# Expert stage of a two-layer mixture: rank-1 rows before rank-2 rows, units of 256 rows, resident weights

## The edit

- Every list is split by rank: 8 lists of rank 1 and 8 of rank 2. All rank-1 units run first (71), then all rank-2 units (71), each of 256 rows. GpSimd still issues one scatter for 128 rows, two a unit.
- A rank-1 row carries the mean and the standard deviation of the token. The expert stage rebuilds the residual from them and the normalised row, adds it to the weighted result, and the scatter writes the row without addition. Rank-2 scatters add, as before. Between the two families GpSimd waits for all scatters once; waits between experts are gone, and so are the stores of the residual in the routing stage.
- All experts' weights are loaded once, late in the routing stage, into memory that the activations of the finished chunks held. W1 is split once. In the expert stage the unit's expert is read into a register on TensorE, ScalarE and VectorE, and addresses of weights are computed from it. ScalarE copies the high part, VectorE the low part, and rows are split straight from PSUM.
- Sixteen result buffers of 256 rows take the place of eight of 512.
- In the routing stage one addition moves from GpSimd to VectorE, the rank counts are kept for 16 lists, and the tables of units are computed in fewer steps over 128 partitions.

The diff, cut to its core:

```diff
-PADS = CT
+UT = 2
+UROWS = UT * P
...
+W_COL, ID_COL, SD_COL, MEAN_COL = P, P + 1, P + 2, P + 3
+LISTS = 2 * EXPERTS
 PADROW = EXPERTS * CAP
-UNITS = 2 * TOKENS // CT + EXPERTS - 1
+PAD_GROUPS = 2 * EXPERTS
+FAMILY = PADROW + EXPERTS * PADS
+FAM_UNITS = TOKENS // UROWS + EXPERTS - 1
+UNITS = 2 * FAM_UNITS
 LOG_MAX = float(np.log(100.0))
...
+def run_families(eng, unroll, depth, reach, step):
+    def known(s):
+        return lambda lag: Unit(unroll, None, s - lag) if 0 <= s - lag < UNITS else None
+    def steady(first, last):
+        rounds = (last - first) // unroll
+        with eng.Fori(0, rounds) as i:
+            for k in range(unroll):
+                step(lambda lag: Unit(unroll, i, first + k - lag))
+        return first + rounds * unroll
+    for s in range(depth):
+        step(known(s))
+    done = steady(depth, FAM_UNITS)
+    for s in range(done, FAM_UNITS + reach):
+        step(known(s))
+    done = steady(FAM_UNITS + reach, UNITS)
+    for s in range(done, UNITS + reach):
+        step(known(s))
 def wait(eng, sem, value, alone=False):
...
     early_sems.close()
+    W_TILES = EXPERTS * FB
+    w2_all = xres[:, 0:W_TILES, :]
+    w1_raw = xres[:, W_TILES:2 * W_TILES, :].rearrange("p (e f) c -> p e (f c)", e=EXPERTS)
+    w1_top = xres[:, 2 * W_TILES:3 * W_TILES, :].rearrange("p t c -> p (t c)")
+    w1_rest = xres[:, W_TILES:2 * W_TILES, :].rearrange("p t c -> p (t c)")
     with ExitStack() as tmp:
...
-    sp.wait_ge(tables, 1)
-    with sp.Fori(0, EXPERTS) as e:
-        first = sp.value_load(pad_row[0:1, bass.ds(e, 1)], min_val=0, max_val=PADROW - PADS)
-        sp.dma_start(lists[bass.ds(first, PADS), :], c_pads).then_inc(pads, 16)
-    sp.wait_ge(pads, 16 * EXPERTS)
+    sp.dma_start(b2_all[:, :], B2.rearrange("e c -> (e c)").partition_broadcast(P)).then_inc(experts_loaded, 16)
+    sp.wait_ge(s["v_ready"], 2 * W_TILES // CHUNK)
+    for half in range(2):
+        of = slice(EXPERTS // 2 * half, EXPERTS // 2 * half + EXPERTS // 2)
+        sp.dma_start(w1_raw[:, of, :], W1[of, :, :].rearrange("e c f -> c e f")).then_inc(experts_loaded, 16)
+        sp.dma_start(w2_all[:, FB * of.start:FB * of.stop, :],
+                     W2[of, :, :].rearrange("e (f p) c -> p (e f) c", p=P)).then_inc(experts_loaded, 16)
+    sp.wait_ge(r_step, 1)
+    for family in range(2):
+        with sp.Fori(0, EXPERTS) as e:
+            first = sp.value_load(pad_row[0:1, bass.ds(e + EXPERTS * family, 1)], min_val=0, max_val=2 * FAMILY - PADS)
+            sp.dma_start(lists[bass.ds(first, PADS), :], c_pads[bass.ds(e * PADS, PADS), :]).then_inc(pads, 16)
+    sp.wait_ge(pads, 16 * LISTS)
...
+    nc.scalar.activation(listed[t.slot(4)][:, :, :, MEAN_COL], mv5[a][:, :, 0:1].to_broadcast([P, CHUNK, 2]),
+                         ACT.Copy).then_inc(s["v_ready"], 1)
...
+    if t := at(LAG["xab"]):
+        freed(dve, s["x_done"], t, 4)
+        nc.vector.tensor_tensor(xab[t.slot(4)][:, :, :], xa[t.slot(2)][:, :, :], here(t), ALU.add).then_inc(s["xab_ready"], 1)
...
     wait(dve, s["r5_ready"], t.count(1, 1))
+    nc.vector.reciprocal(listed[t.slot(4)][:, :, :, SD_COL],
+                         r5[a][:, :].rearrange("p (j o) -> p j o", o=1).to_broadcast([P, CHUNK, 2]))
...
+        then(nc.vector.tensor_tensor(of_unit[:, 0:2], at_row[:, :], const("family"), ALU.add))
+        dve.wait_ge(units_turned, 1)
+        for table, k in ((unit_row, 0), (unit_expert, 2)):
+            nc.vector.tensor_copy(table[:, :].rearrange("p (k u) -> p k u", k=2),
+                                  b_g[0:1, P * k:P * k + 2 * P].rearrange("p (k u) -> p k u", k=2)[:, :, 0:FAM_UNITS]).then_inc(tables, 1)
+        dve.wait_ge(experts_loaded, 16 * 5)
+        dve.wait_ge(s["v_ready"], CHUNKS)
+        nc.vector.tensor_scalar(w1_top.bitcast(I32), w1_rest.bitcast(I32), -4096, None, ALU.bitwise_and).then_inc(experts_split, 1)
+        dve.wait_ge(experts_split, 1)
+        nc.vector.tensor_tensor(w1_rest, w1_rest, w1_top, ALU.subtract)
     @block.gpsimd
     def _(pool):
         def step(at):
-            if t := at(LAG["xab"]):
-                wait(pool, s["xa_ready"], t.count(1, 1), alone=True)
-                freed(pool, s["x_done"], t, 4)
-                nc.gpsimd.tensor_tensor(xab[t.slot(4)][:, :, :], xa[t.slot(2)][:, :, :], here(t), ALU.add).then_inc(s["xab_ready"], 1)
             if t := at(LAG["scatter"]):
                 wait(pool, s["slot_ready"], t.count(1, 1), alone=True)
...
-    YW = 8
...
+    YW = 16
+    rowsin = buf("rowsin", 8, [P, UT, ROW])
...
-    rows_loaded = [sem(f"c_rows_loaded{i}") for i in range(4)]
-    w_loaded = [sem(f"c_weights_loaded{i}") for i in range(4)]
-    added = [sem(f"c_added{i}") for i in range(2)]
-    ADDED = 16 * CHUNK
+    rows_loaded = [sem(f"c_rows_loaded{i}") for i in range(8)]
+    added = [sem(f"c_added{i}") for i in range(4)]
+    ADDED = 16 * UT
     TURN, FC1, FC2 = range(3)
-    DEPTH, UNROLL = 2 * YW + 2, 2 * YW
+    DEPTH, UNROLL = YW + 2, YW
+    b_x, b_h = banks[2][:, 0:UROWS], [bank[:, 0:UROWS] for bank in fc1_banks]
...
+        return eng.value_load(unit_expert[0:1, bass.ds(t.count(), 1)], min_val=0, max_val=EXPERTS - 1)
     with nc.Block() as block:
         @block.sync
                 t = at(0)
                 if not t:
                     return
-                a = t.slot(2)
-                first = sp.value_load(unit_row[0:1, bass.ds(t.count(), 1)], min_val=0, max_val=PADROW)
-                freed(sp, s["x_turned"], t, 4)
-                freed(sp, s["ids_ready"], t, 4)
-                sp.dma_start(rowsin[t.slot(4)][:, :, :], lists[bass.ds(first, CT), :].rearrange("(p j) c -> p j c", j=CHUNK)).then_inc(rows_loaded[t.slot(4)], 16)
-                e = sp.value_load(unit_expert[0:1, bass.ds(t.count(), 1)], min_val=0, max_val=EXPERTS - 1)
-                freed(sp, s["fc1_done"], t, 4, FB)
-                sp.dma_start(w1e[t.slot(4)][:, :], W1[e]).then_inc(w_loaded[t.slot(4)], 16)
-                freed(sp, s["h_ready"], t, 4, FB)
-                sp.dma_start(b1e[t.slot(4)][:, :], b1_all[:, bass.ds(e * FB, FB)]).then_inc(w_loaded[t.slot(4)], 16)
-                freed(sp, s["fc2_done"], t, 4)
-                sp.dma_start(w2e[t.slot(4)][:, :, :], W2[e].rearrange("(f p) c -> p f c", p=P)).then_inc(w_loaded[t.slot(4)], 16)
-                freed(sp, s["ys_ready"], t, 4)
-                sp.dma_start(b2e[t.slot(4)][:, :], B2[e].partition_broadcast(P)).then_inc(w_loaded[t.slot(4)], 16)
-            run_steps(sp, UNITS, UNROLL, DEPTH, step)
+                first = sp.value_load(unit_row[0:1, bass.ds(t.count(), 1)], min_val=0, max_val=2 * FAMILY - UROWS)
+                freed(sp, s["x_turned"], t, 8)
+                freed(sp, s["ids_ready"], t, 8)
+                freed(sp, s["yw_ready"], t, 8)
+                sp.dma_start(rowsin[t.slot(8)][:, :, :],
...
     @block.tensor
     def _(pe):
         def step(at):
             if t := at(TURN):
-                a = t.slot(2)
-                wait(pe, rows_loaded[t.slot(4)], (t.group(4) + 1) * 16)
-                freed(pe, s["xT_ready"], t, 1)
-                for j in range(CHUNK):
-                    mm = nc.tensor.transpose(b_x[:, P * j:P * j + P], rowsin[t.slot(4)][:, j, 0:P], ident)
+                wait(pe, rows_loaded[t.slot(8)], (t.group(8) + 1) * 16)
+                freed(pe, s["x_split"], t, 1)
+                for j in range(UT):
+                    mm = nc.tensor.transpose(b_x[:, P * j:P * j + P], rowsin[t.slot(8)][:, j, 0:P], ident)
                 mm.then_inc(s["x_turned"], 1)
             if t := at(FC1):
                 a = t.slot(2)
+                wait(pe, s["hi_ready"], t.count(1, 1))
+                wait(pe, s["lo_ready"], t.count(1, 1))
                 wait(pe, s["x_split"], t.count(1, 1))
-                wait(pe, w_loaded[t.slot(4)], (t.group(4) + 1) * 64)
                 for f in range(FB):
                     wait(pe, s["h_ready"], t.count(FB, f + 1 - FB))
-                    block_of = slice(P * f, P * f + P)
-                    nc.tensor.matmul(fc1_banks[f], w_hi[a][:, block_of], x_hi[a][:, :], start=True, stop=False)
-                    nc.tensor.matmul(fc1_banks[f], w_hi[a][:, block_of], x_lo[a][:, :], start=False, stop=False)
-                    nc.tensor.matmul(fc1_banks[f], w_lo[a][:, block_of], x_hi[a][:, :],
-                                     start=False, stop=True).then_inc(s["fc1_done"], 1)
+                    mine = slice(P * f, P * f + P)
+                    nc.tensor.matmul(b_h[f], w_hi[a][:, mine], x_hi[a][:, :], start=True, stop=False)
+                    nc.tensor.matmul(b_h[f], w_hi[a][:, mine], x_lo[a][:, :], start=False, stop=False)
+                    nc.tensor.matmul(b_h[f], w_lo[a][:, mine], x_hi[a][:, :], start=False, stop=True).then_inc(s["fc1_done"], 1)
             if t := at(FC2):
                 a = t.slot(2)
+                e = expert_of(pe, t)
                 wait(pe, s["h_ready"], t.count(FB, FB))
                 freed(pe, s["ys_ready"], t, 2)
```

(138 more changed lines are left out.)

134 lines of the change are left out of this document (51 added, 83 removed).

## What the kernel has to compute

```python
x = shifted_window_attention_and_mlp(x)        # block 1
x = x + decay_mix_and_mlp(ln(x))               # block 2: decayed sums over the images, then an MLP
# block 3, 16384 tokens of 128 channels, 8 experts, 2 of them for each token
v = (x - mean(x)) / sqrt(var(x) + 1e-5)
p = softmax(v @ Wg)                            # [tokens, 8]
w, expert = top_k(p, 2)                        # best is rank 1, second is rank 2
w = w / (sum(w) + 1e-6)
y = 0
for k in range(2):
    h = gelu(v @ W1[expert[:, k]] + b1[expert[:, k]])     # 128 -> 512
    y += w[:, k] * (h @ W2[expert[:, k]] + b2[expert[:, k]])   # 512 -> 128
out = x + y
```

## Baseline

| what | value |
|---|---|
| median of the timed runs | 2052.14 us (2048.56 to 2056.67) |
| the profiled execution: own time, span | 2047.37 us, 2045.6 us |
| busy share of the span: TensorE, VectorE, ScalarE, GpSimd | 86%, 70%, 61%, 72% |
| busy in 1500 to 1600 us: TensorE, VectorE, ScalarE, GpSimd | 100.00, 64.87, 49.14, 78.41 us |
| busy in 1900 to 2000 us: TensorE, VectorE, ScalarE, GpSimd | 60.93, 34.26, 25.74, 80.66 us |
| DMA share in 1500 to 1600 us, and in 1900 to 2000 us | 0.83, 0.55 |
| GELU of the expert stage, 128x512 | 690 ns each |
| VectorE waiting for a free result buffer in the expert stage | 109.9 us, 37 times |

### Profiler output for the unedited kernel

How to read it: one execution, slowest core, us unless ns; L and a number is a source line. 1 busy time by engine, 2 the same in 40 slices (tenths; PEclk the granted TensorE clock), 3 DMA queues, 4 the chain that set the end, 5 groups by cost and what they waited for, 6 DMA issues and landing times. The chain is left out here.

```text
span 2045.6 us, 55689 instructions
## 1 busy us (share of the span) xinstructions
PE 1756.8 (86%) x16591; PEld 1387.2 (68%) x16591; DVE 1438.0 (70%) x4926; ACT 1245.9 (61%) x2732; POOL 1470.7 (72%) x1756
## 2 busy tenths in 40 slices
PE   1999999999999799994999888890899999888840
PEld 1677777777767699983666665660799988778740
DVE  4688888888888499985898878873566655555520
ACT  0688888888888555544888777771445444444310
POOL 2588888888888387772377566676387778788786
PEclk9999999999999799996999888995899999999975
DMA  2000000000000000000122111123788878777743
GB/s 76 18 14 14 13 13 14 13 14 13 14 14 8 1 1 0 0 0 3 41 66 64 52 56 52 56 69 88 168 160 162 158 148 152 141 134 146 134 41 28
DMA packets 170441, 120.85 MB, mean 59 GB/s; under 512 B 29530, under 2 KB 147362, under 8 KB 170146
## 3 DMA queue, kind: packets, MB, share of 16 engines
q1 hardware_dynamic: 118524, 81.88, 14.7%
q0 software_dynamic: 49088, 35.69, 12.8%
q10 hardware_dynamic: 2678, 1.54, 0.3%
HBM read 74.79 MB, written 46.76 MB: 59 GB/s over the span
## 5 line engine op out<-in xcount | busy, mean ns | idle before, releaser
L1580 POOL DMA_INDIRECT out_dram<-c_yw,c_ids x284 | 463.0, 1630 | 154.3 <-DMA out_dram<-c_yw,c_ids 63.5
L1414 POOL DMA_INDIRECT lists<-b_listed,b_slots x256 | 249.6, 975 | 140.8 <-DVE b_slots L1284 69.4
L1512 ACT ACTIVATE c_xT<-s_bank 128x512 f32<-128x512 f32 x71 | 42.5, 598 | 239.2 <-PE s_bank L1479 239.2
L800 POOL TENSOR_TENSOR qm<-qkT,qmask 128x256 f32<-128x256 f32 x256 | 160.6, 627 | 23.0 <-ACT qkT L688 23.0
L1047 PE MATMUL s_bank<-b_xT,wT 128*128 128x512 f32 x256 | 140.4, 658 | 26.1 <-ACT b_xT L1146 20.9
L764 DVE TENSOR_TENSOR prob<-s_bank,bias_tab 128x1024 f32<-128x1024 f32 x128 | 155.5, 1215 | 0.8 <-PE s_bank L623 0.8
L654 PE MATMUL s_bank<-qm,km 64*128 64x256 f32 x1024 | 146.8, 406 | 0.0
L594 PE MATMUL bank<-vx,prob 128*64 128x18 f32 x4096 | 143.4, 213 | 0.0
L707 ACT ACTIVATE root<-s_bank 128x1024 bf16<-128x1024 f32 x128 | 131.0, 1024 | 19.0 <-PE s_bank L654 12.1
L594 PEld LDWEIGHTS bank<-vx,prob 128*64 128x64 f32 x4096 | 130.6, 139 | 16.2 <-issue 1.2
L784 POOL TENSOR_SCALAR o_hat<-o_p,mv,rstd 128x128 f32<-128x128 f32 x128 | 101.5, 793 | 55.2 <-ACT rstd L679 55.1
(11 more groups left out here) (255 smaller groups left out, 4907.5 us busy)
## 6 DMA issues: line engine op xcount, KB each, us to landing
c_rowsin<-lists SPq DMA_DIRECT2D x71, 260.0 KB, 3.3
c_w1e<-in_L_ffn_W_dram SPq DMA_DIRECT2D x71, 256.0 KB
c_w2e<-in_L_ffn_W_dram SPq DMA_DIRECT2D x71, 256.0 KB
c_b2e<-in_L_ffn_b_dram SPq DMA_DIRECT2D x71, 64.0 KB
out_dram<-c_yw,c_ids POOLq DMA_INDIRECT x284
lists<-b_listed,b_slots POOLq DMA_INDIRECT x256, 2.4
x_in<-in_x_dram SPq DMA_DIRECT2D x48, 64.0 KB
out_dram<-xres SPq DMA_DIRECT2D x48, 64.0 KB
```

Source lines behind the costliest of these rows:

```text
L800: nc.gpsimd.tensor_tensor(qm[a][:, w, :, :], qkT[a][:, NWIN * w:NWIN * w + NWIN].rearrange("p (o n) -> p o n", o=1).to_broadcast([P, 4, NW ...
L1414: pool.indirect_dma_start(lists, bass.IndirectOffsetOnAxis(ap=slots[t.slot(4)][:, 2 * j + k:2 * j + k + 1], axis=0), listed[t.slot(4)][:, ...
L1580: pool.indirect_dma_start(out, bass.IndirectOffsetOnAxis(ap=ids[t.slot(2 * YW)][:, j:j + 1], axis=0), yw[t.slot(YW)][:, j, :], None, compu ...
```

## On the chip

The edit saved 3.1% of the run time.

The changed kernel took 1990.51 us (median of four runs, 1988.1 to 1993.83) against 2054.4 us of the kernel before on the same chip: ratio 0.9692, 95% interval 0.9661 to 0.9722, so faster. The profiled spans are 1986.3 and 2045.6 us, 59.3 us apart.

The account below looks back on a forecast made before the run. GpSimd's scatters were taken to bound the expert stage, TensorE its rank-1 half after the change: 270 + 277 + about 8 us gives 555 in place of 592; with an earlier start and routing savings, about 42 us less: 2010 us, range 1962 to 2066.

Parts of the forecast that it names:

- 592 - 555: Expert stage: 592 us before, from first accumulating scatter to end of span; 555 us forecast after, from both rank halves and landing.
- GpSimd sets the pace of the kernel before: Expert stage before: TensorE, at 6.78 us a unit, runs ahead until result buffers are full, then GpSimd's scatters set the pace.
- In rank 1 the pace passes to TensorE, 71 x 3.8 = 270 us: Expert stage, rank-1 half: plain scatters cost GpSimd about 2.6 us a unit, so TensorE paces at 3.8 us, 270 us in all.
- the 0.4 us above half a unit: Rank-1 units: 3.8 us over 3.4 us, for weight loads not halved, hand-offs twice as often and expert register reads.
- The 1.15 us taken for a register read: Cost of reading the expert into a register, taken from 1.15 us between two issues on the DMA queue.
- A rank-2 unit still 3.9 us, 277 us: Expert stage, rank-2 half: scatters still accumulate, GpSimd needs 3.9 us a unit of 256 rows, 71 units take 277 us.
- 548 us of the 592 us: Expert stage before: 284 accumulating scatters at 1.63 us plus gaps of about 0.30 us fill 548 of 592 us.
- The first scatter 10 us earlier, a landing of 8 us: Expert stage: resident weights and smaller first unit start output scatters about 10 us earlier; a landing adds about 8 us.
- The addition moved to VectorE may give 5 us back: Routing stage: moving the addition to VectorE may save 5 us.
- The strongest way to the other side: Expert stage: exposed register reads and address work make TensorE's units 4.5 us, 142 take 639 us, ending near 2090; slower: 0.20.

## Looking back

### Why the prediction was right, and which terms were off

The prediction was 2010 us with a range of 1962 to 2066, 42 us less; measured were 1990.51 us, 64 us less (59.3 us between the profiled executions). The direction and the range held, the size was a third short. Its terms do not add up to its 42 us either: 592 - 555 is 37 us, with the 10 us of an earlier start 47, and with the 5 us of the routing stage 52.

The main cause of the gain is that GpSimd, whose scatters into the output pace the expert stage, stopped losing time between and inside its accumulating scatters. It is not that half of the scatters became plain. Three parts carry it:

- Waits for landed scatters: in the kernel before, gaps above the normal 0.30 us between output scatters add up to 35.5 us, of which 26.9 us are waits at a change of expert and at the two last units, which hold only padding: there a row may add to a token that the unit before is still adding to. With these alone taken out of the kernel before, by output blocks that never meet, the gaps fell to 9.2 us, the kernel took 2020.46 us, 30.4 us less than the kernel before beside it, and the time from the first output scatter to the last (the stretch) 558.6 us after 584.6. Another 6.2 us, at the second and third unit, are waits that the change removes too and no run took out.
- Scatters lengthened by VectorE: an undisturbed accumulating scatter takes 1.55 us, and the time above that (the excess) adds up to 22.1 us before and 4.8 us after. With those waits taken out, the weight split left out and the rows split from PSUM besides, the excess fell from 22.3 to 5.7 us, the stretch from 558.6 to 539.9 us, and the kernel took 2007.71 us. With the weight traffic alone left out of the kernel before, the excess stayed at 23.4 us and the kernel gained 8.9 us, so the traffic is a small part.
- The earlier start: the idle time before GpSimd's first output scatter fell from 32.61 to 22.16 us. No run isolates it.

Against this, rank-1 units took 270.8 us where 142 accumulating scatters at 1.55 + 0.30 us would take 263 us. From the stretches: 584.6 - 536.5 = 48.1 us, and 11.2 us of earlier start, are the 59.3 us between the spans.

Point by point:

- "GpSimd sets the pace of the kernel before": right. Taking out its waits alone moved the kernel by 30 us.
- "In rank 1 the pace passes to TensorE, 71 x 3.8 = 270 us": that the pace leaves GpSimd was right, it waits 131.1 us for VectorE's results there. The size was met, 270.8 us or 3.81 us a unit, but by luck, as the reasons given for the 0.4 us above half a unit (weight loads, hand-offs, register reads) were wrong. TensorE repeats a rank-2 unit, with the same register read and computed addresses, in 3.43 us, 0.04 us over half of 6.78. The 1.15 us taken for a register read ran from one issue's start to the next and held the 0.38 us of the issue itself. With the residual left out of rank-1 units they fell to 3.48 us, their half by 23.8 us to 247.0, and the kernel to 1968.24 us, so the difference goes with the residual work of VectorE and ScalarE, a term that the prediction did not have. Of the 23.8 us some 11 stand at two pauses, where VectorE is idle for 2.70 and 2.81 us for a reason that stays open.
- "A rank-2 unit still 3.9 us, 277 us": mis-sized. It took 3.74 us, 265.7 us for the half. The prediction carried over a mean of 1.63 us that held 0.08 us of interference by VectorE, and did not ask which operations of VectorE the change removes. This is the largest term that failed, 11 us.
- "548 us of the 592 us": right as a sum of scatters and normal gaps, but the remaining 44 us were not taken apart, and so the waits for landed scatters, the largest part of the gain, were never named. The forecast got them by adding up the new stage from units, which holds no such waits; that they came into the forecast is luck too.
- "The first scatter 10 us earlier, a landing of 8 us": 11.2 us and 7.1 us.
- "The addition moved to VectorE may give 5 us back": it gave back nothing; the last list scatter starts at 1419.57 us after 1420.30.
- The strongest way to the other side, a TensorE slowed to 4.5 us a unit by register reads and 2090 us: it did not occur.

Where the gain of the plain scatters went: two of them need 2.5 us of GpSimd, two accumulating ones 3.7 us, and a rank-1 unit takes 3.81 us for other reasons. With the rank-1 scatters made accumulating again the kernel took 1999.48 us (its interval overlaps that of the kernel after) and its stretch of scatters 539.2 us in place of 536.5, though GpSimd was busy 85 us longer.

### What to carry to other kernels

When an engine paces a stage, split its time into work, normal gaps, long gaps and lengthened instructions before pricing a change; here the last two were 58 us, and the cheaper scatter bought 3. Before making an operation cheaper, find the next engine's time for the same unit: two accumulating scatters took 3.72 us, and a rank-1 unit 3.81 us with its residual, so nothing was left for the cheaper ones. Grouping rows so that targets in flight never meet removes the waits of accumulating scatters: with all scatters accumulating in the new order, the long gaps came to 7.2 us in place of 35.5.

### What was not expected of the hardware

VectorE lengthens the scatters that GpSimd prepares. In the kernel before, one that starts while VectorE is idle takes about 1.55 us. One that starts while an operation on SBUF is under way (a masking, a product, a subtraction, on 128x512) ends 1.43 to 1.49 us after that operation does, and so takes up to 2.05 us. The bias addition, which reads its first input from PSUM, did not do this: 11 scatters under it took 1.59 us, and only two of them were long. Nor did a subtraction that began within 0.05 us before the scatter (24 scatters, 1.56 us). The kernel after shows it at the split of all weights, where list scatters of 0.96 us come to 2.77 and 4.86 us (timelines of GpSimd and VectorE):

```profile
1394.92 2.77 POOL L1455 DMA_INDIRECT lists<-b_listed,b_slots  x1 [0.31 <-issue]
1395.29 2.27 DVE L1443 TENSOR_SCALAR xres<-xres 128x4096 int32<-128x4096 int32 x1
1397.60 4.42 DVE L1445 TENSOR_TENSOR xres<-xres 128x4096 f32<-128x4096 f32 x1
1397.99 4.86 POOL L1455 DMA_INDIRECT lists<-b_listed,b_slots  x1 [0.30 <-issue]
1403.16 0.96 POOL L1455 DMA_INDIRECT lists<-b_listed,b_slots  x1 [0.30 <-issue]
```

The first scatter had run for 0.37 us when the masking began, and ended 0.13 us after it. The second began 0.39 us into the subtraction and ended 0.83 us after it, against 0.96 us of an undisturbed one. By the Trainium skill (SBUF — State Buffer, SBUF: two separate sides) GpSimd and VectorE hold a pair of SBUF ports exclusively, and a VectorE operation in a mode that uses both ports, such as a float32 copy in SBUF, keeps GpSimd from writing the descriptors of its transfers. The trace agrees, for a masking in place of a copy, with 2.77 us in place of 0.96. By the same section of the Trainium skill an operation with two SBUF inputs takes the pair against a GpSimd operation that reads SBUF. The trace agrees if the indirect scatter, whose row numbers lie in SBUF, counts as one: 4.86 us, for as long as the subtraction lasted.

At 256 columns TensorE's unit cost 3.43 us, about half of 6.78 us at 512 columns: the unchanged number of weight loads a unit set no floor above that. The two pauses of the rank-1 units show on GpSimd as gaps of 4.63 and 4.75 us. They lie 16 units apart, which fits the turns of the loop, and without the residual no gap of that size is left; their cause was not tried.
